# A four-layer graph network: the sort's one-hots from spread rows, its mask on TensorE and ScalarE, its attribute terms on TensorE

## The edit

High parts of the source ids are transposed once, stored to DRAM and read back so that each partition holds the rows of a whole chunk; one VectorE compare then makes the transposed one-hots of a chunk, in place of TensorE's transposes and ScalarE's copies. The mask is added in PSUM by a product (an identity with `not_later`, which is 0 or -1), and ScalarE's Relu writes the masked pairs, in place of VectorE's multiplication. The attribute terms are made by three transposes and three products of each chunk on TensorE, with copies on ScalarE, and two payload columns are copied once for all steps.

```diff
+        hi_rows_dram = nc.dram_tensor("hi_rows", (BLOCK_GROUPS * P, P), I16).ap()
...
-        hi_hot_T = [take([GROUP, P], F16) for s in range(RING)]
+        not_later = take([GROUP, P], F16)
...
+        hi_rows = [take([K * P], I16) for s in range(RING)]
...
+        hi_hot_T = [take([K, P], F16) for s in range(RING)]
...
# sync engine
+            def load_hi_rows(n, s):
+                sp.dma_start(hi_rows[s], hi_rows_dram.rearrange("(a c) e -> a (c e)", a=1)
+                             [:, bass.ds(n * (K * P), K * P)].broadcast_to([P, K * P])).then_inc(hi_rows_loaded[s], 16)
...
+            with sp.Fori(0, LOOPS - 1) as i:
+                for s in range(RING):
+                    n = i * RING + s
+                    sp.wait_ge(attr_T_made, n + 1)
+                    load_attr(n + RING, s)
+                    sp.wait_ge(hi_hot_T_made, n + 1)
+                    load_hi_rows(n + RING, s)
...
# TensorE, at the start and then in each chunk
+            pe.wait_ge(src_split_made, 1)
+            for g in range(BLOCK_GROUPS):
+                last = nc.tensor.transpose(hi_rows_ps[:, g, :], src_hi[:, g * P:(g + 1) * P], ident[:])
+            last.then_inc(hi_rows_T_made, 1)
...
+                    for b, at in enumerate((0, P, K * EDGE_F - P)):
+                        last = nc.tensor.transpose(attr_T_ps[:, b, :], attr_row[:, at:at + P], ident[:])
+                    last.then_inc(attr_T_made, 1)
+                    pe.wait_ge(hi_hot_T_made, n + 1)
-                    for g in range(NSG + 2):
+                    for g in range(NSG + 1):
                         if g < NSG:
                             a, m = STEP_GROUPS[g]
                             c, r = n * NSG + g, (s * NSG + g) % RING
-                            pe.wait_ge(hot_T_copied, c + 1)
+                            pe.wait_ge(same_masked, c + 1)
+                            nc.tensor.matmul(same_ps[r][:, 0:m, :], ident_b[:], not_later[:, 0:m, :],
+                                             start=True, stop=False)
                             for j in range(m):
-                                last = nc.tensor.transpose(hot_T_ps[r][:, j, :], hi_hot[s][:, a + j, :], ident_b[:])
-                            last.then_inc(hot_T_made, 1)
+                                last = nc.tensor.matmul(same_ps[r][:, j, :], hi_hot_T[s][:, a + j, :],
+                                                        hi_hot_T[s][:, a + j, :], start=False, stop=j == m - 1)
+                            last.then_inc(same_made, 1)
...
-                                last = nc.tensor.matmul(same_ps[r][:, j, :], hi_hot_T[r][:, j, :], hi_hot_T[r][:, j, :],
-                                                        start=True, stop=True)
-                            last.then_inc(same_made, 1)
...
+                    for b in range(2):
+                        nc.tensor.matmul(attr_sums_ps[:, b * steps_each * HEADS:(b + 1) * steps_each * HEADS],
+                                         attr_T[:, b, :], weights, start=True, stop=True)
+                    nc.tensor.matmul(attr_sums_ps[:, 2 * steps_each * HEADS:], attr_T[:, 2, :],
+                                     weights[:, (steps_each - 1) * HEADS:], start=True, stop=True).then_inc(attr_sums_made, 1)
...
# ScalarE
+                    act.wait_ge(attr_T_made, n + 1)
+                    nc.scalar.activation(attr_T, attr_T_ps, ACT.Copy).then_inc(attr_T_copied, 1)
...
-                        nc.scalar.activation(hi_hot_T[r][:, 0:m, :], hot_T_ps[r][:, 0:m, :], ACT.Copy)\
-                            .then_inc(hot_T_copied, 1)
+                        nc.scalar.activation(same_hi[r][:, 0:m, :], same_ps[r][:, 0:m, :], ACT.Relu)\
+                            .then_inc(same_masked, 1)
+                    act.wait_ge(attr_sums_made, n + 1)
+                    nc.scalar.activation(sorted_sb[:, chunk(n), 2:PAYLOAD],
+                                         attr_sums_ps.rearrange("p (k h) -> p k h", k=K), ACT.Copy)\
+                        .then_inc(attr_sums_copied, 1)
...
# VectorE, at the start and then in each chunk
+            step(v.tensor_copy(hi_rows_out, hi_rows_ps))
...
+            step(v.tensor_copy(sorted_sb[:, :, 0], dst_f[:]))
+            step(v.tensor_copy(sorted_sb[:, :, 1], key[:]))
...
+                dve.wait_ge(hi_rows_loaded[s], turn * 16)
+                v.tensor_scalar(hi_hot_T[s].rearrange("p k e -> p (k e)"), hi_rows[s], row[:], None, ALU.is_equal)\
+                    .then_inc(hi_hot_T_made, 1)
...
-                    dve.wait_ge(attr_loaded[s], (i + 1) * 16)
-                    step(v.tensor_tensor(attr_products, attr[s][:].unsqueeze(2).broadcast_to([P, K, HEADS, EDGE_F]),
-                                         att_w[:, :, 2 * HEAD_D:].unsqueeze(1).broadcast_to([P, K, HEADS, EDGE_F]),
-                                         ALU.mult))
-                    dve.sem_inc(attr_used, 1)
-                    v.tensor_reduce(sorted_sb[:, chunk(n), 2:PAYLOAD], attr_products, AX.X, ALU.add)
-                    v.tensor_copy(sorted_sb[:, chunk(n), 0], dst_f[:, chunk(n)])
-                    v.tensor_copy(sorted_sb[:, chunk(n), 1], key[:, chunk(n)])
-                    for g, (a, m) in enumerate(STEP_GROUPS):
-                        c, r = n * NSG + g, (s * NSG + g) % RING
-                        dve.wait_ge(same_made, c + 1)
-                        dve.wait_ge(group_placed, c + 1)
-                        v.tensor_tensor(same_hi[r][:, 0:m, :], same_ps[r][:, 0:m, :],
-                                        later[:].unsqueeze(1).broadcast_to([P, m, P]), ALU.mult)\
-                            .then_inc(same_masked, 1)
```

More of the change, by code:

```diff
@@ L176, in build @@
         take = carver(region[:])
-        src_hi = take([STEPS + K])
+        src_hi = take([BLOCK_GROUPS * P])
         src_lo = take([STEPS + K])
@@ L208, in build @@
         ones_b = take([P], F16)
+        hi_rows_out = take([BLOCK_GROUPS, P], I16)
+        attr_T = take([3, P])
+        edge_w_rows = take([HEADS])
+        edge_w = take([P // EDGE_F, HEADS])
+        edge_w_mask = take([P // EDGE_F])
+        edge_w_at = take([P // EDGE_F])
         take = carver(hot_area[:])
@@ L220, in build @@
         direct_T = U[:].rearrange("p t d -> p (t d)")
+        take = carver(H[:].rearrange("p t d -> p (t d)"))
+        hi_rows = [take([K * P], I16) for s in range(RING)]
+        take = carver(R[:].rearrange("p t d -> p (t d)"))
+        hi_hot_T = [take([K, P], F16) for s in range(RING)]
         ids_row = [sb(f"ids_row{s}", [P, KP[s] * P], I16) for s in range(RING)]
@@ L269, in build @@
             .rearrange("p (k t) -> p k t", k=K)
-        attr_products = gathered[1].rearrange("p k w -> p (k w)")[:, 0:K * HEADS * EDGE_F]\
-            .rearrange("p (k h f) -> p k h f", k=K, h=HEADS)
         degree = [sb("degree_s", [P, TILES]), sb("degree_d", [P, TILES])]
@@ L314, in build @@
         same_ps = [bank[3 + s][:, :].rearrange("p (j e) -> p j e", j=GROUP) for s in range(RING)]
-        hot_T_ps = [bank[b][:, 0:256].bitcast(F16).rearrange("p (j e) -> p j e", j=GROUP) for b in (2, 5)]
+        attr_T_ps = bank[2][:, 0:3 * P].rearrange("p (b e) -> p b e", b=3)
+        attr_sums_ps = bank[5][:, 0:K * HEADS]
+        hi_rows_ps = psum[:, 0:BLOCK_GROUPS * P].rearrange("p (g e) -> p g e", g=BLOCK_GROUPS)
         count_ps = bank[6][:, 0:TILES]
@@ L350, in build @@
         tables_made = sem("tables_made")
-        hot_T_made = sem("hot_T_made")
-        hot_T_copied = sem("hot_T_copied")
+        src_split_made = sem("src_split_made")
+        hi_rows_T_made = sem("hi_rows_T_made")
+        hi_rows_made = sem("hi_rows_made")
+        hi_rows_stored = sem("hi_rows_stored")
+        hi_rows_loaded = [sem(f"hi_rows_loaded{s}") for s in range(RING)]
+        hi_hot_T_made = sem("hi_hot_T_made")
+        attr_T_made = sem("attr_T_made")
+        attr_T_copied = sem("attr_T_copied")
+        attr_sums_made = sem("attr_sums_made")
+        attr_sums_copied = sem("attr_sums_copied")
         same_made = sem("same_made")
@@ L357, in build @@
         attr_loaded = [sem(f"attr_loaded{s}") for s in range(RING)]
-        attr_used = sem("attr_used")
         payload_made = sem("payload_made")
@@ L445, in build @@
         chunk = lambda n: bass.ds(n * K, K)
+        WEIGHTS = 10 + P // EDGE_F
         ID_SPANS = [(a, min(P, FETCHED - a)) for a in range(0, FETCHED, P)]
@@ L471, in _ @@
                 sp.dma_start(tile, a).then_inc(weights_loaded, 16)
+            with nc.allow_non_contiguous_dma(reason="a word of each head and feature"):
+                for j in range(P // EDGE_F):
+                    sp.dma_start(edge_w_rows[j * EDGE_F:(j + 1) * EDGE_F, :],
+                                 att.rearrange("a (h q) -> q (a h)", h=HEADS)[2 * HEAD_D:, :]).then_inc(weights_loaded, 16)
             sp.dma_start(src_term_at_start[0:PAD_EDGES, :].rearrange("(p s) h -> p (s h)", s=STEPS),
@@ L522, in store_running, with load_attr @@
```

(115 more changed lines are left out.)

## The computation

```python
edge_index = jnp.stack([src, dst])             # the edges come ordered by dst
h = jnp.maximum(_layernorm(x), 0.0)
x = x + L0(h, edge_index, ...)                 # mean of neighbours, two products, row norm
h = jnp.maximum(_layernorm(x), 0.0)
x = x + L1(h, edge_index, edge_attr_16, W, a)  # attention, below
h = jnp.maximum(_layernorm(x), 0.0)
x = x + L2(h, edge_index, ...)                 # five rounds of max over edges
h = jnp.maximum(_layernorm(x), 0.0)
x = x + L3(h, edge_index, ...)                 # both directions, degree norm, gelu

# L1, the only user of the edge attributes (4 heads, 16 features of an edge)
e = einsum("ehd,hd->eh", Wh[src], a_src) + einsum("ehd,hd->eh", Wh[dst], a_dst) \
    + edge_attr @ a_edge.T
e = where(e >= 0, e, 0.2 * e)
attention = softmax(e, axis=1)                 # over the heads
msg = attention[:, :, None] * Wh[dst]
h_prime = zeros_like(Wh).at[src].add(msg)
```

## Where the time went without the edit

| | |
|---|---|
| median (lowest to highest) of 3 executions | 7601.99 us (7598.73 to 7602.25) |
| profiled execution: its own time / span of the trace | 7604.91 us / 7603.0 us |
| TensorE matmul busy, share of the span | 6013.8 us, 79% |
| VectorE busy | 5686.3 us, 75% |
| GpSimd busy | 4722.5 us, 62% |
| ScalarE busy | 1208.1 us, 16% |
| granted TensorE clock, mean | 0.901 |
| HBM read and written | 382.91 and 368.02 MB |

### Profiler output for the unedited kernel

How to read it: one execution, slowest core, us unless ns; L and a number is a source line. 1 busy time by engine, 2 the same in 40 slices (tenths; PEclk the granted TensorE clock), 3 DMA queues, 4 the chain that set the end, 5 groups by cost and what they waited for, 6 DMA issues and landing times.

```text
span 7603.0 us, 130213 instructions
## 1 busy us (share of the span) xinstructions
PE 6013.8 (79%) x37952; PEld 3738.9 (49%) x37953; DVE 5686.3 (75%) x16837; ACT 1208.1 (16%) x2377; POOL 4722.5 (62%) x4567
## 2 busy tenths in 40 slices
PE   2444445593999949998799969997899969997798
PEld 2333322262555525555455545554555545554677
DVE  9777799887999978777687758876787768776323
ACT  0111124440111101111111111111111111000121
POOL 0777775003777756777677767777677767776100
PEclk9855578796999979999899979999999979998899
DMA  1000022351333323333233323333333333333221
GB/s 36 10 10 10 10 74 89 121 170 44 119 113 113 112 74 119 128 123 122 95 125 129 122 93 127 129 122 118 101 129 124 122 96 123 122 122 131 95 81 58
DMA packets 338292, 752.60 MB, mean 99 GB/s; under 512 B 108474, under 2 KB 234200, under 8 KB 302328
## 3 DMA queue, kind: packets, MB, share of 16 engines
q1 hardware_dynamic: 145880, 458.94, 16.0%
q0 software_dynamic: 145920, 249.73, 13.0%
q10 hardware_dynamic: 46368, 42.60, 2.2%
HBM read 382.91 MB, written 368.02 MB: 99 GB/s over the span
## 4 chain that ended last, share of the span: by engine, by line
PE 29%; POOL 26%; DVE 18%; issue 18%; DMA 5%; DVEq 2%; ACT 1%; POOLq 0%; ACTq 0%; SPq 0%
POOL edge_rows L595 24%; PE psum L745 16%; DMA edge_rows<-table,src_i 4%; PE psum L809 4%; PE psum L803 4%; DVE edge_rows L1453 3%; DVE hot_area L1403 3%; PE psum L794 2%; DVE hot_area L1347 2%; DVE hot_area L1350 2%; POOL R L595 2%; PE psum L718 1%; PE psum L706 1%; ACT region L923 1%; DVE region L1079 1%
## 5 line engine op out<-in xcount | busy, mean ns | idle before, releaser
L745 PE MATMUL psum<-region,hot_area 128*128 128x384 bf16 (+1 forms) x27600 | 4557.1, 328 | 182.6 <-DVE hot_area L1403 125.8
L745 PEld LDWEIGHTS psum<-region,hot_area 128*128 128x128 bf16 x27600 | 2674.9, 97 | 2064.0 <-DVE hot_area L1403 190.4
L595 POOL DMA_INDIRECT edge_rows<-table,src_i x2990 | 2980.4, 997 | 1035.6 <-issue 905.6
L1403 DVE TENSOR_SCALAR hot_area<-ids_row,node_id 128x512 bf16<-128x512 int16 x6900 | 2337.9, 363 | 200.7 <-PE psum L745 193.6
L1453 DVE SCALAR_TENSOR_TENSOR edge_rows<-edge_rows,key 128x128 f32<-128x128 f32 x3680 | 1264.6, 344 | 554.4 <-DMA edge_rows<-table,src_i 548.6
L599 POOL DMA_INDIRECT payload_sorted<-sorted_sb,dst_i x782 | 873.5, 1117 | 407.4 <-issue 237.5
L595 POOL DMA_INDIRECT edge_rows<-wide_table,dst_i x598 | 681.0, 1139 | 182.2 <-issue 182.2
L988 ACT ACTIVATE region<-psum 128x384 f32<-128x384 f32 (+1 forms) x1104 | 454.2, 499 | 2031.1 <-PE psum L745 2029.4
L1362 DVE TENSOR_TENSOR region<-region,psum 128x512 f32<-128x512 f32 (+1 forms) x336 | 206.1, 629 | 377.6 <-PE psum L803 375.6
L718 PE MATMUL psum<-region 128*128 128x25 f16 x1564 | 126.7, 216 | 375.5 <-DVE region L1161 375.5
L783 PE MATMUL psum<-hot_area 128*128 128x400 bf16 x992 | 241.7, 399 | 225.0 <-DVE hot_area L1350 225.0
(11 more groups left out here) (272 smaller groups left out, 4277.0 us busy)
## 6 DMA issues: line engine op xcount, KB each, us to landing
running_d<-edge_rows SPq DMA_DIRECT2D x230, 1088.0 KB
hot_area<-pair_counts SPq DMA_DIRECT2D x34, 1600.0 KB, 7.1
running_s<-edge_rows SPq DMA_DIRECT2D x46, 1088.0 KB
edge_rows<-table,src_i POOLq DMA_INDIRECT x2990
pair_counts<-hot_area SPq DMA_DIRECT2D x200, 200.0 KB
ids_row<-fetched_ids_d ACTq DMA_DIRECT2D x230, 128.0 KB, 3.0
R<-pair_counts SPq DMA_DIRECT2D x16, 1600.0 KB, 7.0
payload_sorted<-sorted_sb,dst_i POOLq DMA_INDIRECT x782
```

The costliest lines, as they stand in the source:

```text
L595: pool.indirect_dma_start(out=out_, out_offset=None, in_=table_, in_offset=bass.IndirectOffsetOnAxis(ap=index, axis=0)).then_inc(done, 16)
L745: last = nc.tensor.matmul(fetched_ps[s][j][:, 0:PARTS * width], node_hot[g][:, b, j * P:(j + 1) * P], parts[:, t, :, 0:width], start=t == ...
L1403: made = v.tensor_scalar(node_hot[g][:, b, 0:KP[s] * P], ids_row[s][:], node_id[:, t:t + 1], None, ALU.is_equal)
```

## A guess before measuring

Rounds through TensorE and ScalarE were taken to end each sort chunk at 10.8 us, above VectorE's 9.2 us floor: 46 x (17.1 - 10.8) = 290 us saved, 5 to 10 us back at the start, 7315 us, range 7250 to 7390.

## On the chip

The kernel now needs 4.9% less time.

The kernel with the change takes 7223.91 us (median; 7215.7 to 7226.53), beside 7600.36 us for the kernel before in the same comparison: a ratio of 0.9505, 95% interval 0.9493 to 0.9516. The profiled execution has a span of 7219.9 us, 383.1 us less than before.

The account below looks back on a forecast made before the run.

Parts of the forecast that it names:

- a loop through VectorE: Sort: one chunk loops through VectorE and TensorE, 17.12 us, 46 times; 2.89 us of attribute work and the masks leave VectorE.
- rounds of about 6 us: Sort chunk: placing starts some 4.5 us in, when tables are made; rounds as long as before end it at about 10.8 us.
- the forecast of 7315 us: Whole kernel: predicted time after the change, range 7250 to 7390 us; chance of faster 0.94, the same 0.02, slower 0.04.
- The floor of 9.2 us: Sort chunk: VectorE's remaining work of 7.7 us plus 1.5 us for the new compare.
- bounded at 1.5 us: Sort chunk: the added VectorE compare of 128x2176 int16, taken as 4.25 times the 363 ns for 512 elements.
- the low end of the range: Whole kernel: 7250 us, the fastest time in the predicted range, with chunks of 9.4 us.
- The cost at the start: Before the sort's loop: source rows are transposed, stored and spread, giving back some 5 to 10 us.
- The slower way through the load of spread rows: Sort: 557 KB loads take 13 us, 5 us of work behind; 18 us a chunk, about 7650 us; any slower result 0.04.
- over 200 us of slack: GpSimd's 782 scatters end near 1282 us; their next batch, from 1825 us, moves 290 us earlier, leaving over 200 us.

## Looking back

### Why the prediction was right in direction and too small

The main cause: before, VectorE's masks stood behind its one-hots and attribute terms in each chunk of the sort, so all rounds between VectorE, TensorE and ScalarE came one after the other with that work. The change takes VectorE out of the rounds, and they run beneath its one-hots. A chunk went from 17.34 to 8.82 us, 46 times. VectorE's order accounts for it: 6.52 us of masks and waits between them and 2.89 us of attribute terms and payload copies leave it, a compare of 0.93 us comes in, and 17.34 - 6.52 - 2.89 + 0.93 = 8.86 us. Moving the mask, with the payload columns copied once but the rest on VectorE as before, brought the chunk to 10.83 us and the kernel to 0.9623 of its time, where the whole change has 0.9505; in that run the transposed one-hots also had the change's larger room.

The rows on which the second and third point below rest. Before, the copy and the product of pairs of one group, and VectorE's masks behind the first two (which run from 492.24 us for 1.28 us):

```profile
493.81 0.60 ACT L923 ACTIVATE region<-psum 128x512 f16<-128x512 f16 x1 [9.95 <-PE psum L720]
...
494.46 0.61 PE L706 MATMUL psum<-region 128*128 128x128 f16 x4 [0.32 <-ACT region L923]
...
495.11 0.69 DVE L1161 TENSOR_TENSOR region<-psum,later 128x512 f16<-128x512 f32 x1 [1.58 <-PE psum L706]
496.92 0.69 DVE L1161 TENSOR_TENSOR region<-psum,later 128x512 f16<-128x512 f32 x1 [1.12 <-PE psum L706]
498.10 0.29 DVE L1161 TENSOR_TENSOR region<-psum,later 128x128 f16<-128x128 f32 x1 [0.48 <-PE psum L706]
```

After, in a chunk whose placing begins at 410.67 us, the second and the third Relu of five:

```profile
409.93 0.60 ACT L984 ACTIVATE region<-psum 128x512 f16<-128x512 f32 x1 [0.26 <-PE psum L763]
411.80 0.60 ACT L984 ACTIVATE region<-psum 128x512 f16<-128x512 f32 x1 [1.27 <-PE psum L763]
```

Point by point:

- That the sort's chunk is a loop through VectorE, that the rounds wait behind its attribute work, and that both leave its path: right. With the attribute terms put back on VectorE a chunk took 11.45 us, with the masks put back 13.04 us.
- The step that failed: "rounds of about 6 us, as now, would end the chunk at about 10.8 us". The 6.52 us between the first mask and the product of places before were taken as the length of the rounds wherever they run. They were 2.95 us of masks (2 x 0.64 + 2 x 0.69 + 0.29) and 3.55 us in which VectorE waited for TensorE. Behind the first two groups each round held a placing, ScalarE's copy of the next transposes, the product of pairs and then the mask. After, the transposed one-hots of the whole chunk are there beforehand, so a round is a Relu and a placing, and ScalarE has masked the first two groups by the time the tables are made. From the tables on, all five groups are placed in 3.7 us (401.81 to 405.49), the time that the one-hots, the compare and their gaps take beside them (401.96 to 405.66). So the rounds no longer add to VectorE's work: in 37 of 46 chunks the product started without a wait, in 9 VectorE waited 3.3 us in all.
- What shortened the rounds has two parts. With the masks alone put back on VectorE in the changed kernel, the stretch from the first mask to the product took 4.28 us instead of 6.52, so 2.2 us went with the transposes and copies; the forecast named the copies and gave them no price. The rest, down to 3.7 us, came with the mask's move.
- In size, the difference of the chunk, 10.8 - 8.8 = 2.0 us, makes 46 x 2.0 = 92 us, where the forecast of 7315 us was 91 us too slow. That the two agree so well is partly luck: the mean chunk before was 17.34 us, not the 17.12 us of the one that was read (10 us more to gain), and the medians differ by 10 us less than the 386 us counted in the traces.
- The floor of 9.2 us, VectorE's own work of 7.7 us and the new compare, was too high by the compare, bounded at 1.5 us by scaling a 512-element one of 363 ns. It measured 0.92 us for 2176 elements (42.5 us for 46). A straight line through the two leaves an estimated 0.19 us at no elements, a fixed part that the scaling multiplied. With 0.93 us the floor is 7.7 + 0.93 = 8.6 us, against 8.82 measured; the rest is the longer mean chunk (0.22 us). The 0.57 us too much make 46 x 0.57 = 26 us; without them the low end of the range would have been 7224 us instead of 7250, the time that was measured. The Trainium skill's page "VectorE: DVE Perf Modes", section "Side-by-side: where the cycles go for N=2048 bf16", gives four elements a cycle and some 158 cycles of fixed cost for 16-bit data in the fastest mode; by it the compare would take an estimated 0.73 us. The first compare of the trace, before the loop, took 0.78 us, those in the loop 0.93 us, and the measurement decides.
- Which part gave it: the forecast did not split the gain. Without the spread rows, with transposes and copies on TensorE and ScalarE again, the kernel ran at 0.9496 of before, the same as with them. VectorE is then without the compare (0.93 us), but waits for the last placing in all 46 chunks, 0.80 us on average: the rounds end the chunk. So the forecast's picture of rounds that end the chunk was not far off; in the change the two paths are nearly level.
- The cost at the start: 5 to 10 us forecast, 5.7 us measured, for other reasons in part. The transposes of the rows and their copy delayed VectorE's first one-hot from 12.20 to 15.40 us, 3.2 us; the rest are constants and the two payload columns copied once, which the forecast did not name. The compare showed no wait for the storing and spreading of the rows.
- The slower way through the load of spread rows (13 us a load, 18 us a chunk) did not occur: VectorE's compare shows no wait for the 544 KB load.
- GpSimd's scatters were forecast to keep over 200 us of slack; the last one starts at 1275.8 us (before, 1281.9), and their next batch starts at 1442.5 us, so 167 us were left. Right in effect, but a sort much faster still could run into them.

What stays open: how far the spread rows would pay if VectorE's one-hots were made shorter, and what the mask's move would give if the copies kept their room for two groups. Neither was tried. Nor was the granted TensorE clock the same in the runs compared: over 170 to 340 and 340 to 510 us it was 0.79 and 0.82 with the spread rows, 0.97 and 0.98 without them. Whether that helped the latter no run shows.

### What to carry to other kernels

When an engine does both a long piece of work of its own and a short step of a ping-pong with others, the place of the short step in its instruction order is worth more than its duration: here the masks were about 3 us busy, and moving them, with room to copy ahead, saved 6.5 us a chunk. Before you forecast that a chain of rounds will set the new time, take out of its measured length every step that leaves (here the masks, and the copies and products of pairs too), and compare what is left with the work it will run beneath. While one engine is busy throughout, its own instructions are the whole sum: price each by a row with its fixed part, not by scaling a short one. And look at how near the next path is: here the rounds were as long as the work above them, so taking the 0.93 us compare off VectorE, with the transposes back on TensorE, gained nothing.

### What the runs showed of the hardware

GpSimd's scatter instruction waited for VectorE's one-hot. A scatter took 0.96 us as a rule. One that started while the 128x2176 one-hot was running took 2.2 to 3.1 us and ended 0.83 us after the one-hot's end, whenever it had started: all 45 such scatters of the sort before and all 45 after lie between 0.826 and 0.837 us. One that the one-hot found running took 0.95 to 1.4 us. After, beside the one-hot of 401.96 to 404.39 us:

```profile
402.84 2.38 POOL L647 DMA_INDIRECT payload_sorted<-sorted_sb,dst_i  x1 [0.30 <-issue]
```

The Trainium skill's page "GPSIMD Engine Reference", section "8. Key points", says that GpSimd shares its SBUF interfaces with VectorE and contends with instructions that have two SBUF inputs; the one-hot has two, and the trace agrees. VectorE's one-hot showed no stretch: 2.42 to 2.43 us beside scatters, 2.41 to 2.44 us before the first of them. The compare did: 0.78 us without a scatter beside it (2 of 47), 0.92 to 0.93 us with one (45). Here GpSimd had slack, so its waiting cost nothing.

In the kernel before, the granted TensorE clock moved without moving the time. The view by stages of before, over two stretches of the sort (span, busy time of each engine, PEclk, DMA share, GB/s), reads

```profile
170.00:340.00 170.00, 71.04 (x973) 59.61 (x970) 122.21 (x188) 31.35 (x54) 133.23 (x117) 0.98 0.05 10
340.00:510.00 170.00, 71.12 (x987) 60.07 (x987) 121.97 (x188) 31.14 (x54) 134.33 (x118) 0.52 0.06 10
```

In the first stretch nearly all of it was granted at the upper level of 2.4 GHz, in the second nearly all at the lower of 1.2 GHz, with the same work in each (71.04 and 71.12 us of matmul records, 188 VectorE instructions), and the chunks took 17.1 and 17.6 us by turns in both: the rows show no difference in what TensorE did ahead of the fall. After the change the same two stretches had 0.79 and 0.82.
